# Layer-0 feed-forward and layer-1 attention: order of weight loads at the half-way point, and where two stages wait for constants

### Which function is being tuned?

```python
x = x + L0_attn(layernorm(x))     # causal linear attention, Taylor feature map, 16 heads
h = layernorm(x)                  # the stage that the change acts in
x = x + (silu(h @ Wg.T / 127) * (h @ Wu.T / 127)) @ (Wd.T / 127)    # hidden size 3072, int weights
x = x + L1_attn(layernorm(x))     # block-local attention with two global blocks, biases bq bk bv bo
x = x + L1_ffn(layernorm(x))      # ternary weights, depthwise convolution, hidden size 4096
```

### What does the change do?

In stage f0 GpSimd issues the down weights of the second half, with their wait for the last D of the first half, ahead of chunk 15 of wgu rather than ahead of chunk 12. The small matmul of f0 and its two waits go behind the first item G. In stage a1 the waits for GpSimd's constants (cst) at the head of TensorE, ScalarE and VectorE go: TensorE waits for them at its first transpose, ScalarE at its first normalization, VectorE not at all; TensorE's wait for the bias bo goes to the output projection, which uses it.

```diff
--- before.py
+++ after.py
@@ -588,7 +588,7 @@
                 g.dma_start(wdA[:, :, :], wd_d[0, :, 0:8, :]).then_inc(w_dn, 16)
                 g.dma_start(wdB[:, :, :], wd_d[0, :, 8:12, :]).then_inc(w_dn, 16)
                 for c in range(3, 24):
-                    if c == 12:
+                    if c == 15:
                         g.wait_ge(s_dn, NT)
                         g.dma_start(wdA[:, :, :], wd_d[1, :, 0:8, :]).then_inc(w_dn, 16)
                         g.dma_start(wdB[:, :, :], wd_d[1, :, 8:12, :]).then_inc(w_dn, 16)
@@ -617,10 +617,12 @@
 
             @blk.tensor
             def _(t):
-                t.wait_ge(cst, 1)
-                t.wait_ge(s_pt, 1)
-                t.matmul(R[:, 3, 0:2], onesf[:, :], part[:, :], start=True, stop=True).then_inc(s_tm, 1)
                 for it in order:
+                    if it == ("G", 0, 0, 1):
+                        t.wait_ge(cst, 1)
+                        t.wait_ge(s_pt, 1)
+                        t.matmul(R[:, 3, 0:2], onesf[:, :], part[:, :], start=True,
+                                 stop=True).then_inc(s_tm, 1)
                     if it[0] == "G":
                         _, ph, c, half = it
                         a = gno[it]
@@ -914,8 +916,6 @@
 
             @blk.tensor
             def _(t):
-                t.wait_ge(cst, 1)
-                t.wait_ge(s_bo, 16)
                 for it in order:
                     if it[0] == "P":
                         _, kind, a, c = it
@@ -986,6 +986,8 @@
                     elif it[0] == "T":
                         _, pr, m, k = it
                         b = use(pr, m, k)
+                        if b == 0:
+                            t.wait_ge(cst, 1)
                         if pr == 7 and m < 16:
                             t.wait_ge(s_p7, m + 1)
                         else:
@@ -1058,6 +1060,7 @@
                         y_done(t, 7, ti)
                         if ti == 0:
                             pj_out(t, banked[("A", 7, 2)])
+                            t.wait_ge(s_bo, 16)
                         for j in range(ND):
                             t.matmul(pj[:, n % 2, :], yT[:, j, 128 * ti:128 * (ti + 1)],
                                      wo[:, j, 512 * n2:512 * (n2 + 1)], start=(j == 0), stop=False)
@@ -1072,7 +1075,6 @@
 
             @blk.scalar
             def _(s):
-                s.wait_ge(cst, 1)
                 for it in order:
                     if it[0] == "P" and it[1] == "q":
                         _, kind, a, c = it
@@ -1129,6 +1131,8 @@
                                      AF.Identity, bias=bia[:, 3, pr:pr + 1]).then_inc(s_y7, 1)
                     elif it[0] == "N":
                         k = ti = it[1]
+                        if k == 0:
+                            s.wait_ge(cst, 1)
                         norm_act_rstd(s, N, k, ti, 1)
                         s.drain()
                         s.activation(nb[:, ti:ti + 1], N.rstd[:, ti:ti + 1], AF.Copy, scale=neg[:, ti:ti + 1])
@@ -1143,7 +1147,6 @@
 
             @blk.vector
             def _(v):
-                v.wait_ge(cst, 1)
                 v.wait_ge(s_bia, 16)
                 v.tensor_scalar(bia[:, 4, :], bia[:, 0, :], 0.125, None, ALU.mult)
                 v.tensor_scalar(bia[:, 3, :], bia[:, 2, :], 2.0, None, ALU.mult).then_inc(s_b2, 1)
```

### Where does the old version spend its time?

The page is one execution under the profiler, slowest core; times in us unless marked ns, Lnnn a source line. Parts: engine busy times, 40 slices in busy tenths (PEclk is TensorE's granted clock), DMA queues, the critical chain, the costliest instruction groups (busy, mean ns, idle before and its releaser), DMA issues. The chain is left out here.

```text
span 2203.5 us, 35508 instructions; the slowest of 8 cores (2183.7 to 2203.5 us)
## 1 busy us (share of the span) xinstructions
PE 1919.9 (87%) x12314; PEld 893.7 (41%) x12314; DVE 1181.3 (54%) x2093; ACT 1104.2 (50%) x2053; POOL 92.9 (4%) x151
## 2 busy tenths in 40 slices
PE   4899999987799995999988777777789899979999
PEld 2443333333344442444433444443334344434444
DVE  4334656455355421513635666666669588884442
ACT  5677777656311000111214667777768588873331
POOL 0000000000000000000000000000055100000000
PEclk9999999988899997999998888898889899989999
DMA  7204555200488506721001000100100422242331
GB/s 188 42 1 125 173 172 163 49 1 1 87 228 230 162 1 124 210 39 39 1 1 30 11 11 11 30 11 2 39 2 1 157 74 77 77 134 82 112 115 74
DMA packets 65180, 170.14 MB, mean 77 GB/s; under 512 B 4464, under 2 KB 37232, under 8 KB 57840
## 3 DMA queue, kind: packets, MB, share of 16 engines
q1 hardware_dynamic: 58496, 134.31, 18.8%
q0 software_dynamic: 6512, 33.56, 8.6%
HBM read 167.85 MB, written 33.55 MB: 91 GB/s over the span
## 5 line engine op out<-in xcount | busy, mean ns | idle before, releaser
L638 PE MATMUL f0R<-lnT,wgu 128*128 128x512 bf16 x1536 | 336.1, 382 | 25.6 <-DMA wgu<-f0wgu_d 25.6
L397 ACT ACTIVATE a0bq<-a0S 128x1024 bf16<-128x1024 f32 (+1 forms) x320 | 268.9, 893 | 119.3 <-PE a0S L317 118.2
L673 ACT ACTIVATE f0si<-f0R 128x1024 bf16<-128x1024 f32 x48 | 49.2, 1024 | 386.0 <-PE f0R L638 386.0
L638 PEld LDWEIGHTS f0R<-lnT,wgu 128*128 128x128 bf16 x1536 | 151.4, 99 | 210.0 <-issue 31.6
L1365 PE MATMUL g1hp<-q1T,t 128*128 128x512 bf16 x1024 | 226.3, 382 | 7.0 <-DVE g1a L1488 5.5
L1401 PE MATMUL g1hp<-g1t,q1T 128*128 128x512 fp8e4 x1024 | 223.0, 381 | 1.7 <-ACT q1T L1445 1.7
L699 DVE TENSOR_TENSOR f0hT<-f0si,f0R 128x1024 bf16<-128x1024 bf16 x48 | 58.6, 1222 | 224.7 <-PE f0R L638 224.7
L1121 ACT ACTIVATE a1pt<-a1T 128x768 bf16<-128x768 bf16 (+2 forms) x152 | 118.0, 783 | 84.2 <-PE a1T L1001 77.7
L934 PE MATMUL a1pj<-lnT,wqk 128*128 128x512 bf16 x512 | 151.0, 450 | 4.0 <-POOLq L880 4.0
L1365 PEld LDWEIGHTS g1hp<-q1T,t 128*128 128x128 fp8e4 x1024 | 98.9, 98 | 134.2 <-issue 22.0
L1401 PEld LDWEIGHTS g1hp<-g1t,q1T 128*128 128x128 bf16 x1024 | 100.5, 98 | 123.5 <-issue 4.1
(11 more groups left out here) (193 smaller groups left out, 2966.2 us busy)
## 6 DMA issues: line engine op xcount, KB each, us to landing
a0wst<-g1w_d SPq DMA_DIRECT2D x64, 512.0 KB, 4.7
f0wst<-g1w_d SPq DMA_DIRECT2D x32, 1024.0 KB, 6.7
hs_scr<-g1hsp SPq DMA_DIRECT2D x32, 512.0 KB, 3.3
q1T<-hs_scr SPq DMA_DIRECT2D x7, 2048.0 KB, 9.2
wgu<-f0wgu_d POOLq DMA_DIRECT2D x24, 512.0 KB, 7.4
xs<-x SPq DMA_DIRECT2D x8, 1024.0 KB, 12.7
t_scr<-f0wt SPq DMA_DIRECT2D x32, 256.0 KB, 2.6
xo<-xs SPq DMA_DIRECT2D x16, 512.0 KB, 9.1
```

The costliest lines, as they stand in the source:

```text
L397: s.activation(bq[:, u % 4, :, n0:512], sS[:, u % 2, :, n0:512], AF.Square).then_inc(s_sq, 1)
L638: mm = t.matmul(R[:, k % 4, 512 * n2:512 * (n2 + 1)], wgu[:, cc % 3, x, j, :], lnT[:, j, t0 + 512 * n2:t0 + 512 * (n2 + 1)], start=(j == 0 ...
```

### How fast was the old version?

| what | us |
|---|---|
| time, median of 3 runs | 2205.42 |
| lowest of the 3 | 2202.19 |
| profiled execution, its own time | 2205.05 |
| its span (slowest core; the 8 cores have 2183.7 to 2203.5) | 2203.5 |
| TensorE busy in the span | 1919.9 (87%) |
| VectorE busy | 1181.3 (54%) |
| ScalarE busy | 1104.2 (50%) |
| GpSimd busy | 92.9 (4%) |

### What was expected?

TensorE was taken to bound the feed-forward of layer 0, with its half-way pause on the path that sets the end. Gains of 25.6 + 2.2 + 2.2 + 0.6 = 30.6 us gave 2175 us, between 2167 and 2186.

### Faster or slower?

Change in run time: -1.4%.

| kernel | median, us | ratio to before, 95% interval |
|---|---|---|
| before | 2203.36 (5 runs) | |
| after | 2176.57 (5 runs) | 0.9862 [0.9845, 0.9878] |

0.0138 of 2203 us is 30.4 us, with the interval 27 to 34 us. The profiled execution after took 2176.57 us; its slowest core is core 1, with a span of 2175.0 us.

What follows compares the result with a forecast made beforehand.

Steps and rivals of the forecast that it cites:

- The pause, 25.6 us, all of it on the path: Between the feed-forward halves of layer 0: TensorE's idle wait for the first wgu chunk goes, minus 25.6 us.
- The half clock after the pause, 2.2 us: After the half-way pause: 10 matmuls at clock 0.50 take 4.3 us instead of 2.1; this goes, minus 2.2 us.
- Three chunks cover the down weights' load: Start of the second half: chunks 12 to 14 lie ready, and the down weights load under 42 us of matmuls.
- No wait at chunk 15: Second half: down weights share DMA engines with background loads, yet no wait expected, as none came in the first half.
- The forecast's rival: Second half: background loads pass the down weights, chunk 15 comes 22 us late; about 2212 us; no separate chance given.
- The heads, 2.2 and 0.6 us: Stage heads: idle time shrinks by 2.2 us at layer-1 attention (of 4.04) and 0.6 us at the feed-forward (of 1.94).
- the half clock behind the heads stays: After both stage heads: the half clock remains because a pause remains; no gain counted.

### Why was the prediction right?

The forecast was 2175 us, and 2176.57 us were measured.

**The main cause** is the order of loads on GpSimd's queue. Before, the three chunks that the second half of the feed-forward begins with lay on the queue behind 3 MB of down weights, which could go out only when the first half had ended, and TensorE stood still for 25 us on average over the cores; after the change it does not wait there at all. With the issue point of the down weights alone moved behind these chunks the kernel took 2173.76 us, 30 us (24 to 36) less than the kernel before beside it; with the down weights alone put back ahead of the three chunks, and the rest of the change kept, TensorE waited again (26.69 us on the slowest core) and the kernel took 2198.64 us.

**The pause, 25.6 us, all of it on the path:** right. On the eight cores it was 22.2 to 27.1 us before (24.8 us on average) and is 0 after. It was mostly place in the queue: when the three chunks were issued just as late but ahead of the down weights, TensorE waited 6.9 us. The Trainium skill, in "DMA: Bandwidth & Descriptors", section "Queues, rings and completion order", says of the queues on which SyncE and ScalarE issue that on each DMA engine their descriptors are consumed in ring order. On GpSimd's queue the traces show the same: 6.9 us ahead of the down weights against 24.8 us behind them.

**The half clock after the pause, 2.2 us:** right. From the first down-weight matmul of the first half to the last of the second the cores took 337.1 us without a pause, and with it 2.1 us more than the pause itself; a pause of 7 us cost the same 2.1 us as one of 25 us. The Trainium skill, in "TensorE: Matmul & The Clock Gate", section "What's actually happening", says that the throttled clock is the default and that activity releases it. The trace agrees: after the pause 10 matmuls ran at 0.50, the lower of the two levels, and those behind them at 0.99.

**Three chunks cover the down weights' load:** right, with 11 us to spare. Chunk 15 landed about 30 us after the second half began and was needed after 41 us (the forecast had 42 us; its own terms, three chunks of 64 matmuls at 0.21 us, give 40). With only one chunk ahead TensorE waited 14.9 us for the next and the kernel took 2193.58 us; so two chunks would have been just about enough or just about not, and the third is the margin. That two chunks would do was not run.

**No wait at chunk 15, because the same loads had run side by side in the first half without one:** right in what it concluded, loose in how. The loads did slow each other in the first half: on the slowest core before, the first part of the down weights took 22.0 us to land there, against 16.2 us alone at the half-way point, and one of the first two background loads took 21.2 us. No wait came of it, because VectorE used its first background load only 25 us after it was issued. At the half-way point it uses one every 6.9 us, and after the change, where the down weights load beside them, it waited 13.8 us for them on core 1 (over the whole stage 5.8 to 22.0 us on the eight cores, and 0 before). The forecast's rival, a late chunk 15 and a VectorE that holds PSUM buffers back, 2212 us in all, thus came in part: VectorE's product was some 4 us late, chunk 15 was in time, and TensorE did not wait. The precedent was read on TensorE's waits alone, and these cannot show how near VectorE is to holding TensorE back.

**The heads, 2.2 and 0.6 us:** right in what was argued, too small in all. The forecast took the wait for GpSimd's constants off the attention's head and the small matmul's waits off the feed-forward's. From the last down-weight matmul to the attention's first projection it became 2.4 us shorter (10.24 to 7.85 us, the mean of the cores), and the head of the feed-forward fell from 2.35 us, small matmul included, to 1.67 us. That the half clock behind the heads stays was right too: 10 matmuls at 0.50 or 0.51 in the first 4 us of either stage, before and after. Yet with the heads alone, the down weights left ahead of the three chunks, the kernel was 7 us (4 to 10) faster. The missing part may sit later: in the four kernels profiled with the new heads the attention took 591.2 to 593.6 us, at a granted clock of 0.885 to 0.890, and in the two with the old ones 595.3 and 595.5 us, at 0.882 and 0.883. Each is one execution, and why is open. With the loads already in place the heads' share of the measured time lies inside the noise: a ratio to before of 0.9865 without them, 0.9862 with them.

That the sum of 30.6 us met the measured 30.4 us so closely is therefore in part luck: the loads alone brought 30 us (24 to 36) where the forecast gave them 27.8, and the 2.8 us of the heads cannot be seen on top of them.

### What carries over to other kernels?

A queue that carries both what is needed next and what is needed later should get its issues in the order of need, and a wait that holds back only one of the loads belongs directly ahead of that load. How far to move it is read from two durations, the time until the load behind the bulk lands (here 25 us, 29 us with other loads running beside it) and the work per ready buffer (13.8 us). When a load is put under running work, look at every engine whose loads it will meet, not only at the one that stood still.

### What did the runs show of the hardware?

The attention's length differs between cores and executions by more than the heads are worth, and it goes with the granted clock. These are two windows, of core 1 before and of core 1 after, from 67.9 us after the attention's first matmul to its last projection of q and k (columns: us, then busy us and instructions of TensorE, its weight load, VectorE, ScalarE and GpSimd, granted clock, DMA share, GB/s):

```profile
1190.00:1580.90 390.90, 299.59 (x3193) 161.00 (x3192) 257.48 (x918) 287.67 (x1002) 2.63 (x5) 0.87 0.06 11
```

```profile
1166.60:1552.30 385.70, 296.68 (x3192) 160.23 (x3192) 256.06 (x911) 286.15 (x997) 2.64 (x5) 0.88 0.05 11
```

The same number of matmuls took 2.9 us less busy time and 2.3 us less idle time. Over all cores and kernels profiled the attention took from 588 to 600 us, the five shortest at a granted clock of 0.89, the five longest at 0.87 to 0.88. What sets which length a core gets was not found.

When the down weights and the background loads share the DMA engines, both become slower. These are three issues of the slowest core before: the first part of the down weights at the stage's head, one of the two background loads issued beside it, and the first part of the down weights at the half-way point, where no background load was under way (KB, us from issue to landing).

```profile
f0wdA<-f0wd_d POOLq DMA_DIRECT2D x1, 2048.0 KB, 22.0
...
f0wst<-g1w_d SPq DMA_DIRECT2D x1, 1024.0 KB, 21.2
...
f0wdA<-f0wd_d POOLq DMA_DIRECT2D x1, 2048.0 KB, 16.2
```

The mean of the eight cores is 20.4 us for the down weights' first part beside the background loads and 14.9 us alone, and the median background load took 6.7 us. After the change the first background load at the half-way point is issued only 11 us after the down weights; on core 1 it took 18.1 us to land, the down weights' first part took 16.9 us (16.0 us before, alone), and the first chunk of wgu behind them landed 27.9 us after their issue on the mean of the cores, against 24.0 us before. The Trainium skill says in "DMA: Bandwidth & Descriptors", section "Queues, rings and completion order", that each DMA engine takes its queues in turn, packet by packet. That both sides paid agrees; how the cost divides between them was not measured.
